# Count stage: the sums and roundings of z's second and third part spread over two blocks

**Trace summary.** How to read it: one execution, slowest core, us unless ns; L and a number is a source line. 1 busy time by engine, 2 the same in 40 slices (tenths; PEclk the granted TensorE clock), 3 DMA queues, 4 the chain that set the end, 5 groups by cost and what they waited for, 6 DMA issues and landing times. The chain is left out here.

```text
span 1718.7 us, 33714 instructions
## 1 busy us (share of the span) xinstructions
PE 1550.2 (90%) x11582; PEld 1355.7 (79%) x11582; DVE 1035.1 (60%) x1831; ACT 1030.2 (60%) x1884; POOL 83.3 (5%) x117
## 2 busy tenths in 40 slices
PE   4777775999999999989999899999999999999696
PEld 4666664999999999986666799987789998777465
DVE  5799996699999999985545212133231122776661
ACT  2466556788888888863344465656665555566121
POOL 3000000000000000002000100000000000110213
PEclk9899998999999999999999899999999999999898
DMA  7325550364464647007661444445554444656211
GB/s 202 106 64 133 140 149 15 105 147 83 106 142 88 142 93 155 2 14 158 140 144 32 100 126 109 125 113 143 130 133 123 125 111 116 168 142 162 65 46 40
DMA packets 236970, 190.60 MB, mean 111 GB/s; under 512 B 107275, under 2 KB 231625, under 8 KB 236849
## 3 DMA queue, kind: packets, MB, share of 16 engines
q1 hardware_dynamic: 226938, 176.22, 43.1%
q0 software_dynamic: 6368, 9.36, 2.3%
q10 hardware_dynamic: 3542, 3.46, 0.9%
HBM read 114.58 MB, written 53.86 MB: 98 GB/s over the span
## 5 line engine op out<-in xcount | busy, mean ns | idle before, releaser
L1654 PE MATMUL ps_sets<-arena,kinds_mem 125*125 125x195 bf16 (+1 forms) x2500 | 444.7, 249 | 30.8 <-DVE kinds_mem L1395 18.7
L1379 ACT ACTIVATE kinds_mem<-ed_rows,es_mask 125x625 bf16<-125x625 f32 x500 | 366.3, 809 | 62.5 <-PE ps_sets L1660 32.3
L1660 PE MATMUL ps_sets<-arena,kinds_mem 125*125 125x195 bf16 (+1 forms) x2300 | 393.8, 248 | 0.0
L1654 PEld LDWEIGHTS ps_sets<-arena,kinds_mem 125*125 125x125 bf16 x2500 | 342.5, 137 | 38.8 <-DVE kinds_mem L1395 25.6
L2855 ACT ACTIVATE onewide<-ring 125x625 fp32r (+1 forms) x325 | 222.5, 720 | 168.7 <-PE oneps L2572 95.3
L1660 PEld LDWEIGHTS ps_sets<-arena,kinds_mem 125*125 125x125 bf16 x2300 | 315.0, 137 | 0.0
L2544 PE MATMUL oneps<-onewide,parts_a 125*128 125x376 f32 (+1 forms) x2000 | 294.1, 309 | 8.1 <-ACT onewide L2852 8.1
L2544 PEld LDWEIGHTS oneps<-onewide,parts_a 125*128 125x128 f32 x2000 | 292.3, 190 | 9.0 <-DVEq L2633 8.4
L2572 PE MATMUL oneps<-oneparts_b,onewide 125*125 125x512 f32 x1000 | 234.6, 395 | 0.0
L2572 PEld LDWEIGHTS oneps<-oneparts_b,onewide 125*125 125x125 f32 x1000 | 184.5, 185 | 48.6 <-DVE onefull L2707 1.9
L1387 DVE TENSOR_TENSOR kinds_mem<-kinds_mem,blk 125x2500 bf16<-125x2500 bf16 x120 | 182.4, 1520 | 42.2 <-ACT kinds_mem L1379 29.9
(11 more groups left out here) (447 smaller groups left out, 1808.4 us busy)
## 6 DMA issues: line engine op xcount, KB each, us to landing
ring<-counts SPq DMA_DIRECT2D x50, 683.6 KB
ring<-countsT SPq DMA_DIRECT2D x40, 683.6 KB
countsT<-cut_mem SPq DMA_DIRECT2D x107, 136.7 KB
blk<-counts SPq DMA_DIRECT2D x20, 546.9 KB
counts<-blk SPq DMA_DIRECT2D x3, 3418.0 KB
counts<-kinds_mem SPq DMA_DIRECT2D x2, 3418.0 KB
ed_rows<-ed_dram SPq DMA_DIRECT2D x16, 273.4 KB
ring<-countsT SPq DMA_DIRECT2D x10, 410.2 KB
```

The lines of the kernel that those rows point to most:

```text
L1379: return k.nc.scalar.activation(kinds_of(k)[:, slot, 0, :], k.ed_b[:, h, :], ACT.Relu, scale=MASK_SCALE, bias=k.es_mask[:, t, h:h + 1])
L1654: t_.matmul(out[0], kind[0], z[0], start=(t == 0), stop=False)
L1660: last = t_.matmul(out[1], kind[1], z[1], start=False, stop=(t == T - 1))
```

**Timings so far.**

| what | value |
|---|---|
| time, median of 3 (lowest to highest) | 1717.62 us (1717.41 to 1719.95) |
| the profiled execution: its time, its span | 1720.46 us, 1718.7 us |
| PE (TensorE) busy over the span | 1550.2 us, 90% |
| DVE (VectorE) busy over the span | 1035.1 us, 60% |
| ACT (ScalarE) busy over the span | 1030.2 us, 60% |
| count stage, first one-hots to last histogram's eviction | 72.7 to 287.7 us |
| 160 to 200 us: PE, DVE, ACT busy of 40 us | 29.17, 36.13, 24.26 us |
| the same stretch: granted TensorE clock | 1.00 |
| from one start to the next, near 190 us: `rest(i, 0)`, `rest(i, 1)` on PE | 1.20, 1.43 us |
| one histogram on PE (half of a pair's 1.36) | 0.68 us |
| `hist_out`, first part, second or third part on ACT, to the next start | 0.65, 0.52, 0.48 us |
| last eviction starts, VectorE's last instruction of the stage ends | 286.91, 293.65 us |

**Reference program.**

```python
z = jnp.einsum('ni,hoi->hno', h, W)                 # 3125 nodes, 4 heads of 64
e = leaky_relu(e_src[:, src] + e_dst[:, dst])       # 103125 edges
alpha = softmax of e over the edges of one dst
out = segment_sum(alpha[:, None] * z_h[src], dst)
```

**Change tried.** The second sums and the third part move into the next block: in a block TensorE first does the second sums of the tile before, then the first sums of this tile, and ScalarE takes the third part of the tile before at `u == 2` and the second part of this tile at `u == 4`. The last tile's second sums and third part follow behind the last block.

```diff
                     for u in range(U):
                         hist_out(j, w, u)
-                        if u % 2 == 0:
-                            part(i, u // 2)
+                        if u == 0:
+                            part(i, 0)
+                        if u == 2 and not (j == 0 and isinstance(w, int)):
+                            part(i - 1, 2)
+                        if u == 4:
+                            part(i, 1)
...
                 for m in range(EARLY):
                     tile(U - 1, U - EARLY + m, m)
+                part(T - 1, 2)
...
                     for u in range(U):
                         histogram(i, u)
-                        if u in (1, 3):
-                            rest(i, u // 2)
+                        if u == 1 and not isinstance(i, int):
+                            rest(i - 1, 1)
+                        if u == 3:
+                            rest(i, 0)
...
                 with pe.Fori(1, T) as i:
                     tile(i)
+                rest(T - 1, 1)
```

**Predicted.** The prediction took a TensorE and ScalarE loop to bound the count stage; 0.84 x 22 = 18.5 us plus 0.6 us for the last two blocks, a saving of 19 us, gave 1698.5 us, range 1695 to 1706.

**After the run.** The kernel now needs 1.3% less time.

The changed kernel takes 1698.05 us (1694.51 to 1699.68), beside 1717.51 us for the kernel before (1716.78 to 1719.95): a ratio of 0.987, 95% interval 0.9857 to 0.9883, or 20.1 to 24.6 us less.

| stretch, us | before | after | difference |
|---|---|---|---|
| up to the first one-hots | 72.72 | 70.21 | -2.5 |
| first one-hots to VectorE's first mask product (end of counting) | 215.01 | 191.01 | -24.0 |
| from there to the end of the span | 1430.97 | 1431.58 | +0.6 |

The account below looks back on a forecast made before the run.

Parts of the forecast that it names:

- What bounds the stage: Count stage: a loop of TensorE and ScalarE sets 8.48 us a block from the fifth block on, against VectorE's 7.47.
- The prediction's list of the loop: Old order: last histogram, its eviction, first part, first sums, two histograms, second part, second sums, and the last histogram again.
- The new loop: Changed order's loop of TensorE and ScalarE: links said to give 7.3 to 7.6 us a block, taken as 7.6.
- allowance for register work ahead of moved instructions: Changed count loop: the reason given for taking 7.6 us a block out of 7.3 to 7.6.
- The last two blocks: End of counting, where ScalarE also makes masks: from about 8.3 to 8.0 us a block, 0.6 us more saved.
- The tail: Sums and third part after the last block: end about 3.6 us after the last eviction starts, hidden behind VectorE's 6.7 us.
- Whether it passes on: After counting: the 19 us saving should pass on whole, since the next stage starts behind VectorE.
- The way to be slower: First sums wait for a third part waiting for the third histogram; at 8.6 us a loop, about 1721 us; slower 0.03.

**Why the prediction was nearly right, and where its sum was too small.**

**What bounds the stage.** The prediction held that the old order was bound by a loop of TensorE and ScalarE, and that VectorE, the busiest engine there (36.13 of 40 us, TensorE 29.17, ScalarE 24.26), had room. That is shown. With 0.61 us more VectorE work in each block the old order took the same time (ratio 0.9998, 0.9987 to 1.0009), while the changed order took 14.8 us more, 0.59 us a block. This is the main cause of the outcome: in most blocks the old order was held at 8.48 us (8.44 on average) by TensorE and ScalarE waiting for each other in turn, and spreading the six steps of a tile over two blocks took that loop below VectorE's 7.47 us, which is now what counts.

The prediction read the 8.48 us as a block's length from the fifth block on. That is VectorE's view, which could run one block ahead. TensorE's first sums come at that pace from the second block on (22 blocks from 87.24 to 273.03 us, 8.44 us each), also while VectorE still ran free at 7.47.

Timelines of the kernel before, 188 to 206 us, TensorE and then ScalarE: one round of the old loop, from the second sums at 192.01 to those at 200.49.

```profile
197.08 0.70 PE L863 MATMUL ps_rest<-head_sums,ident 125*125 x2 [1.09 <-ACT arena L814]
...
198.28 1.36 PE L850 MATMUL ps_hist<-X 128*125 128x125 bf16 x20
200.49 0.70 PE L863 MATMUL ps_rest<-head_sums,ident 125*125 x2 [0.85 <-ACT arena L817]
```

```profile
194.33 0.79 ACT L804 ACTIVATE blk<-ps_hist 125x375 f32 x2 [1.69 <-PE ps_hist L850]
194.99 0.61 ACT L817 ACTIVATE arena<-ps_rest 125x520 f32 x1
195.47 0.82 ACT L804 ACTIVATE blk<-ps_hist 125x375 f32 x2
196.11 0.68 ACT L814 ACTIVATE arena<-head_sums  x1
...
199.17 0.79 ACT L804 ACTIVATE blk<-ps_hist 125x375 f32 x2 [1.71 <-PE ps_hist L850]
199.83 0.61 ACT L817 ACTIVATE arena<-ps_rest 125x520 f32 x1
```

From start to start these are: second sums 1.43, last histogram 0.89, its eviction 0.66, third part 0.48, the next block's first eviction 0.64, first part 0.97 with the start of the first sums, first sums 1.20, third histogram 0.89, its eviction 0.66, second part 0.66 with the start of the second sums. That is 8.48 us. The prediction's list of the loop left out the third part and the two later evictions, and counted two histograms behind the first sums where one is on the loop.

The Trainium skill, in "Perfetto Trace Analysis", section "Identifying the Most-Contended Engine", takes the engine of highest occupancy for the one to optimize first, and judges TensorE by its share of peak matmul work (MFU) and its weight loads rather than by the time its matmuls are busy. By busy time that would be VectorE (36.13 of 40 us; TensorE's weight loads 25.06), and by the run with its work increased nothing was to be gained from it in the old order. The same page's "Optimization Strategy" then looks at that engine's gaps and at what ended them. By that step the trace agrees: VectorE's waits before its one-hots were 16.6 us, all for histograms, and following those back led to the loop.

**The new loop.** The prediction gave 7.3 to 7.6 us for it, though the terms it lists add up to 7.4 to 7.6, and took 7.6 as its block, with an allowance for register work ahead of moved instructions. With VectorE's scaling left out the loop showed itself at 7.36 us on average, and the stage shortened by only 2.3 us against the changed kernel. So the allowance was not needed, and VectorE's 7.47 us holds instead. This is the first mis-sized term: from the last eviction of block 0 to that of block 22, 185.81 us became 164.87, which is 7.49 us a block instead of 7.6, and 20.9 us saved where 18.5 were predicted.

One link of it was another than predicted. Timeline of TensorE with VectorE's scaling left out:

```profile
192.93 0.82 PE L858 MATMUL ps_hist<-X 128*125 128x125 bf16 x10 [0.28 <-ACT kinds_mem L807]
```

The prediction led the loop from the last eviction through the second part to the second sums. There that rounding is done at 192.75 + 0.60 = 193.35 us, before the second histogram is (193.59). What TensorE stood for was the last eviction itself, which frees the second histogram's PSUM pair. From the eviction's start (192.09) to the second sums this took 1.50 us; the prediction had 1.6, so the sum hardly noticed.

**The last two blocks**, in which ScalarE also makes masks: from 16.63 to 15.84 us, 0.8 us saved where 0.6 were predicted.

**The first block was left out of the sum.** It now has no second sums (1.43 us, with 0.48 us of wait ahead of them there), and its last histogram's eviction starts 9.47 us after the first one-hots instead of 11.75: 2.3 us more. These three are the whole of the stage's 24.0 us, of which the prediction had 19.1.

**The tail.** The last tile's second sums and third part were added behind the last block and were expected to be hidden behind VectorE. They are: ScalarE's last rounding ends at 263.34 + 0.61 = 263.95 us and VectorE works until 265.67 + 1.46 = 267.13. From the last eviction's start to VectorE's first mask product it is 0.83 us, as before (0.82).

**Whether it passes on.** The stages behind took 1430.97 us before and 1431.58 after, so it did. The forecast of 1698.5 us meets the median of 1698.05 more closely than its sum deserves, and that is in part luck: the sum had 19.1 us, the trace shows 24.0 for the stage, and the ratio's interval is 20.1 to 24.6. Only the difference of the two medians, 19.5, is as small. Executions of one kernel lie 1.6 to 6.6 us apart, which is the size of that miss.

**The way to be slower** was that first sums are held up by a third part that itself waits for a histogram, in a loop of 8.6 us. The wait is really there (0.8 to 0.9 us a block before the first sums), but it is a link of the 7.36 us loop and was counted in it.

**The smaller step.** With the first sums left where they were, and only the second sums one histogram later and the third part behind them, the kernel saved 14.9 us by its ratio. A sum over the same durations, made before that run, gave a block of 7.75 us and 15 us saved; the trace has 7.74 on average. Its first sums stand longer than in the old order, 1.57 against 1.1 us, and it is still faster, so the length of an engine's waits did not say what they cost.

**What to carry to other kernels.**

Where every engine of a steady loop shows idle time, look for a cycle that goes back and forth between engines, and add up its links, starts of instructions and hand-overs, for the old and for the new order. A chain of short dependent steps between two engines is best spread over two iterations, so that each step's partner has other work in between. Then compare the new cycle with the plain sum of the busiest engine's work, for the longer of the two sets the pace. Once that is the engine, work given to it counts in full (0.61 us of 0.61 a block here), and work taken from it counts only down to the cycle (0.11 of 0.61).

**What the runs showed of the hardware.**

VectorE ran its instructions for 160 us (80 to 240) with no gap and at an unchanged 1.46 us for a one-hot, while TensorE and ScalarE worked more densely beside it than before (32.93 and 26.42 us of 40, against 29.17 and 24.26). In the old order TensorE's second sums began 0.05 us after the rounding on ScalarE that they waited for (191.96 to 192.01), while its first sums, which stand behind a register instruction, began 0.25 to 0.28 us after theirs (188.32 to 188.60, and 197.42 to 197.67 in the changed kernel). That the registers cause the difference was not isolated.
